# Attention: the sine table asked for behind the exponential, 1/M moved into the key-value mask, the output projection added in one instruction

### Which function is being tuned?

```
def _phi(x, rf, m):
    norms_sq = sum(x * x, axis=-1)
    proj = einsum('bhtd,md->bhtm', x, rf)
    scale = exp(-norms_sq * 0.5) / sqrt(m)
    return concatenate([cos(proj), sin(proj)], axis=-1) * scale

Q, K, V = heads(x @ wq.T), heads(x @ wk.T), heads(x @ wv.T)
Qf, Kf = _phi(Q, rf, m), _phi(K, rf, m)
KV    = einsum('bhnd,bhnv->bhdv', Kf, V)
QKV   = einsum('bhnd,bhdv->bhnv', Qf, KV)
K_sum = sum(Kf, axis=2)
Z     = maximum(einsum('bhnd,bhd->bhn', Qf, K_sum), 1e-6)
out   = (QKV / Z) @ wo.T          # x = x + out, after a layer norm of x ahead of it
```

### What does the change do?

On ScalarE, a sine of one column is issued directly behind the exponential of L747. On GpSimd, the mask that selects each head's block of the key-value product is filled with 1/M in place of 1. VectorE no longer writes the scaled copy of the query's exponential: it reads the exponential itself, which now has a buffer for each parity of the group, and its wait for the exponential moves from the features' part to the tail's. The projection's result is added to x in one instruction of 128x512 in place of four of 128x128.

```diff
--- before.py
+++ after.py
@@ -288,10 +288,8 @@
         att_t = w2t[:, :, :].rearrange("p f c -> p (f c)")
         xrt = q_t_mem[:, :, :].rearrange("p q n -> p (q n)").bitcast(F32)
         kvm = q_split_mem[:, :, :, :].rearrange("p q t n -> p (q t n)").bitcast(F32).rearrange("p (a j v) -> p a j v", a=4, j=NJ)
-        nrm, scl = [order_key[:, e * NE // 2:(e + 1) * NE // 2, :] for e in range(2)]
-        q_scale = [masked[:, e * NE // 4:(e + 1) * NE // 4, :] for e in range(2)]
-        nrm, scl = [mem.rearrange("p e (t h) -> p (e t) h", h=2 * H) for mem in (nrm, scl)]
-        q_scale = [mem.rearrange("p e (t h) -> p (e t) h", h=H) for mem in q_scale]
+        nrm, *scl = [mem.rearrange("p e (t h) -> p (e t) h", h=2 * H)
+                     for mem in (masked[:, 0:NE // 2, :], order_key[:, 0:NE // 2, :], order_key[:, NE // 2:NE, :])]
         zq = eq[:, 0:3 * GT * H // NT, :].rearrange("p (n e) (t h) -> p n (e t) h", n=3, h=H)
 
         ln = {w: [norms[k][name][0] for name in ("stats", "mv", "var", "neg_mean", "rstd", "shift")] for w, k in ("hx", "ta")}
@@ -431,7 +429,7 @@
             g = nc.gpsimd
             step = Steps(pool, pool_steps)
 
-            m = [step.mark(g.memset(ident[:, :], 0.0)), step.mark(g.memset(kv_mask[:, :, :], 1.0)),
+            m = [step.mark(g.memset(ident[:, :], 0.0)), step.mark(g.memset(kv_mask[:, :, :], 1.0 / M)),
                  step.mark(g.memset(head_mask[:, :], 1.0))]
             g.memset(half_pi[:, :], HALF_PI)
             g.memset(ones_f, 1.0)
@@ -610,10 +608,10 @@
                     pool.wait_ge(S["scale"], b.n())
                     g.tensor_tensor(vk[b.q][:, 0, :, :].rearrange("p t (h d) -> p t h d", h=H),
                                     v_sb.rearrange("p t (h d) -> p t h d", h=H),
-                                    scl[:, :, H:2 * H].unsqueeze(3).broadcast_to([P, GT, H, DH]), ALU.mult)\
+                                    scl[b.q][:, :, H:2 * H].unsqueeze(3).broadcast_to([P, GT, H, DH]), ALU.mult)\
                         .then_inc(S["vk"], 1)
                     g.tensor_copy(vk[b.q][:, 1, :, :].rearrange("p t (h d) -> p t h d", h=H),
-                                  scl[:, :, H:2 * H].unsqueeze(3).broadcast_to([P, GT, H, DH])).then_inc(S["krep"], 1)
+                                  scl[b.q][:, :, H:2 * H].unsqueeze(3).broadcast_to([P, GT, H, DH])).then_inc(S["krep"], 1)
                 if n < 0:
                     for s in range(2):
                         pool.wait_ge(scattered[s], 16 * GT * (NB // 2))
@@ -744,7 +742,8 @@
                     normalise("t", l_, lambda t: row_buf[l_.off % 3][:, t:t + 1, 0:C], "xf")
                 if feat:
                     act.wait_ge(S["nrm"], b.n())
-                    a(scl[:, :, :], nrm[:, :, :], ACT.Exp, scale=-0.5).then_inc(S["scale"], 1)
+                    a(scl[b.q][:, :, :], nrm[:, :, :], ACT.Exp, scale=-0.5).then_inc(S["scale"], 1)
+                    a(half_tanh[1][:, 0:1], half_pi[:, :], ACT.Sin)
                 if tail:
                     act.wait_ge(S["num_psum"], t_.n())
                     a(num_s, T_A[:, :].rearrange("p (t c) -> p t c", t=GT), ACT.Copy)
@@ -1315,10 +1314,8 @@
                 r = None
                 if late:
                     dve.wait_ge(S["wo_psum"], l_.n())
-                    for t in range(GT):
-                        rows_t = x_all[:, l_.tile() + t, :]
-                        ins = v.tensor_tensor(rows_t, rows_t, T_B[:, t * P:(t + 1) * P], ALU.add)
-                    ins.then_inc(S["wo_used"], 1)
+                    x_l = x_all[:, l_.tile():l_.tile() + GT, :]
+                    v.tensor_tensor(x_l, x_l, T_B[:, :].rearrange("p (t c) -> p t c", t=GT), ALU.add).then_inc(S["wo_used"], 1)
                 if late:
                     dve.wait_ge(S["wo_used"], l_.n())
                     l_tok = aggregate("t", stats_of("t", l_))
@@ -1374,13 +1371,13 @@
                 r = choose_next(0, r)
                 if feat:
                     tok = round_(b, 3)
-                    dve.wait_ge(S["scale"], b.n())
                 r = choose_next(1, r)
                 if tail:
 
+                    dve.wait_ge(S["scale"], t_.n())
                     dve.wait_ge(S["numt_psum"], t_.n())
                     zz = T_B[:, :].rearrange("p (t h d) -> p t h d", t=GT, h=H)[:, :, :, 0]
-                    t_tok = MARK(v.tensor_tensor(zq[:, 0, :, :], zz, q_scale[t_.q][:, :, :], ALU.mult))
+                    t_tok = MARK(v.tensor_tensor(zq[:, 0, :, :], zz, scl[t_.q][:, :, 0:H], ALU.mult))
                     r = choose_next(2, r)
                     step.after(t_tok)
                     t_tok = MARK(v.tensor_scalar(zq[:, 1, :, :], zq[:, 0, :, :], 1e-6, None, ALU.max))
@@ -1391,10 +1388,8 @@
                     step.after(t_tok)
                     t_tok = MARK(v.reciprocal(zq[:, 2, :, :], zq[:, 1, :, :]))
                     r = choose_next(5, r)
-                    if feat:
-                        v.tensor_scalar(q_scale[b.q][:, :, :], scl[:, :, 0:H], 1.0 / M, None, ALU.mult)
                     step.after(t_tok)
-                    t_tok = MARK(v.tensor_tensor(zq[:, 0, :, :], zq[:, 2, :, :], q_scale[t_.q][:, :, :], ALU.mult))
+                    t_tok = MARK(v.tensor_tensor(zq[:, 0, :, :], zq[:, 2, :, :], scl[t_.q][:, :, 0:H], ALU.mult))
                     r = choose_next(6, r)
                     if feat:
                         absolute(b, 3)
```

### What did one profiled run look like?

How to read it: one execution, slowest core, us unless ns; L and a number is a source line. 1 busy time by engine, 2 the same in 40 slices (tenths; PEclk the granted TensorE clock), 3 DMA queues, 4 the chain that set the end, 5 groups by cost and what they waited for, 6 DMA issues and landing times.

```text
span 704.6 us, 11280 instructions
## 1 busy us (share of the span) xinstructions
PE 538.7 (76%) x3698; PEld 395.3 (56%) x3698; DVE 451.6 (64%) x1665; ACT 362.3 (51%) x590; POOL 396.2 (56%) x503
## 2 busy tenths in 40 slices
PE   1769888884289999944689988898853299999940
PEld 1326445442079999933445665666433079999940
DVE  7878999864434545424789898998934434546416
ACT  2457666642045455513988797888622035455510
POOL 5223777876667777651223165465654657777640
PEclk9979999997599999976999999999975599999985
DMA  6994110011124433423220132011000123433319
GB/s 199 419 427 171 35 36 31 32 42 37 46 65 120 126 114 102 127 75 67 31 31 5 27 58 46 21 47 33 32 28 27 46 65 116 130 113 101 99 48 347
DMA packets 33728, 65.54 MB, mean 93 GB/s; under 512 B 7689, under 2 KB 17169, under 8 KB 31633
## 3 DMA queue, kind: packets, MB, share of 16 engines
q0 software_dynamic: 13024, 29.41, 15.3%
q1 hardware_dynamic: 20656, 35.55, 13.9%
HBM read 28.45 MB, written 36.49 MB: 92 GB/s over the span
## 4 chain that ended last, share of the span: by engine, by line
PE 32%; DVE 8%; ACT 6%; issue 4%; POOL 3%; DMA 2%; SPq 1%; POOLq 0%; DVEq 0%
PE TB L1480 8%; PE TA L1703 4%; PE F L1471 2%; PE F L1473 2%; PE F L1472 2%; POOL xs_dram L487 2%; PE F L1646 2%; PE TA L1673 2%; PE TA L1466 2%; PE TB L1673 2%; PE TB L1736 1%; PE F L1616 1%; DVE x_all L1320 1%; DVE stats_a L1252 1%; DMA features<-y_dram 1%
## 5 line engine op out<-in xcount | busy, mean ns | idle before, releaser
L545 POOL DMA_INDIRECT y_dram<-pair,scatter_idx x128 | 124.7, 974 | 57.7 <-issue 40.6
L1480 PE MATMUL TB<-ew,hid 128*128 128x128 f32 x1024 | 119.6, 275 | 0.0
L1480 PEld LDWEIGHTS TB<-ew,hid 128*128 128x128 f32 x1024 | 116.9, 192 | 0.3 <-ACT hid L704 0.3
L704 ACT ACTIVATE hid<-F 128x1024 f32<-128x1024 f32 x64 | 65.7, 1026 | 84.3 <-PE F L1473 84.1
L839 DVE CAST xt_part<-TA 128x512 fp32r<-128x512 f32 x32 | 22.1, 692 | 100.0 <-PE TA L1466 100.0
L487 POOL DMA_INDIRECT xs_dram<-features,slot_idx x64 | 66.3, 1036 | 22.5 <-issue 22.5
L487 POOL DMA_INDIRECT xs_dram<-row_buf,slot_idx x64 | 64.7, 1011 | 20.3 <-issue 20.3
L1471 PE MATMUL F<-xt_part,ew_part 128*128 128x512 f32 x128 | 53.0, 414 | 3.0 <-DVE xt_part L840 3.0
L1473 PE MATMUL F<-xt_part,ew_part 128*128 128x512 f32 x128 | 50.4, 394 | 0.0
L1472 PE MATMUL F<-xt_part,ew_part 128*128 128x512 f32 x128 | 49.9, 389 | 0.0
L1518 PE MATMUL F<-w1k,identb 128*128 128x512 bf16 x179 | 48.3, 412 | 0.0
(11 more groups left out here) (316 smaller groups left out, 1283.7 us busy)
## 6 DMA issues: line engine op xcount, KB each, us to landing
xs_dram<-features SPq DMA_DIRECT2D x16, 1056.0 KB, 23.7
ew<-in_L_ffn_W SPq DMA_DIRECT2D x32, 256.0 KB, 3.6
features<-y_dram SPq DMA_DIRECT2D x16, 256.0 KB, 5.3
x_all<-y_dram POOLq DMA_DIRECT2D x14, 256.0 KB, 4.6
x_all<-in_L_attn_a_x SPq DMA_DIRECT2D x8, 256.0 KB, 5.7
y_dram<-pair,scatter_idx POOLq DMA_INDIRECT x128, 2.2
out_dram<-x_all SPq DMA_DIRECT2D x8, 256.0 KB, 6.0
xs_dram<-features,slot_idx POOLq DMA_INDIRECT x64, 2.3
```

The source lines that it names most:

```text
L545: g.indirect_dma_start(y_dram[:, :], bass.IndirectOffsetOnAxis(scatter_idx[s][:, t:t + 1], 0), expert_out[s][:, t, :], None).then_inc(scat ...
L704: a(hid[s][:, 2 * half:2 * half + 2, :], F[:, 2 * half:2 * half + 2, :], ACT.Gelu).then_inc(eh_ready, 1)
L1480: ins = mm(dst[:, t * P:(t + 1) * P], hidden(c, t), w(c), start=(t == 0 and c == 0 and not onto), stop=(t == GT - 1 and c == 3))
```

### What were the times without the change?

| | |
|---|---|
| median of 3 runs | 705.28 us (704.09 to 707.02) |
| the profiled execution, its own time | 706.31 us |
| its span in the profile | 704.6 us, mean granted clock of TensorE 0.901 |
| busy: TensorE, VectorE, ScalarE, GpSimd | 538.7, 451.6, 362.3, 396.2 us |
| the chain that ended last, by engine | PE 32%, DVE 8%, ACT 6%, issue 4%, POOL 3%, DMA 2% |
| its pieces at L1703, L1673 (two tiles), L1320 | 4%, 2% and 2%, 1% of the span |

### Faster or slower?

Run time went down by 0.85%.

| | before | after |
|---|---|---|
| median of 20 executions each | 706.75 us (704.09 to 710.88) | 701.3 us (696.24 to 704.58) |
| ratio to before, 95% interval | | 0.9915 (0.9895 to 0.9934) |
| the profiled execution, its own time | 706.31 us | 697.97 us |
| its span, mean granted clock | 704.6 us, 0.901 | 696.1 us, 0.910 |

The kernel became 0.85% faster. The ratios and their intervals here are taken over all executions and are not quotients of the two medians (that would be 0.9923 for this one). The profiled execution of after is one of the quick ones of its twenty: seven executions at a mean clock of 0.909 or 0.910 took 696.2 to 698.8 us, six at 0.900 or 0.901 took 702.5 to 704.6 us. So its 8.5 us beside the profile of before are more than the typical gain.

What follows compares the result with a forecast made beforehand. VectorE was taken to limit the gain, with steps at clock 0.93 bound by ScalarE and TensorE. Terms 3.6, 0.6, 1.1, 1.1 and 0.4 less 0.3 made 6.5 us off 705.3: 698.8 us, range 695.5 to 702.5.

Steps and rivals of the forecast that it cites:

- the sine table would load in ScalarE's wait behind the exponential: Attention steps, ScalarE: the load fills the 1.07 us idle before the copies, taking 1.0 to 1.1 us off the product's chain.
- VectorE bounds a full-clock step: Attention steps at full clock: VectorE, 21.75 us busy in 23.4 us, limits them; they gain only 0.2 and 0.1 us.
- the three slow steps lose 1.2 us each: Attention steps at clock 0.93, bound by ScalarE and TensorE: each falls from 24.4 to about 23.1 us.
- the term of 3.6 us: Part of the forecast gain: three attention steps at clock 0.93, 1.2 us each.
- The way to the other side: Attention: closer TensorE work lowers full-clock steps' clock, product 5.4 us for 3.7; four such losses and more, ending at 706 us.
- the first step with a tail gains 1.1 us: First attention step having a tail: the table load also stands behind the copies there, so it gains 1.1 us.
- The last step with features and the draining steps: End of the attention pipeline: 1.1 us from the last features step, 0.4 us from the addition in two draining steps.
- the start of the sum: Whole kernel: the 705.3 us from which the forecast gain of 6.5 us was taken.

### Why was the prediction right in its number and wrong in a step?

The main cause of the measured 0.9915 is TensorE's granted clock. Before, TensorE waited 1.4 us or a little more ahead of the key-value product of each middle step of the attention, and in three of the five middle steps of the profile (from the first to the sixth addition of the projection to x) the clock fell from 2.4 to 1.2 GHz in the product. The product then took 5.3 us and not 3.66 us, and the step 24.2 to 24.4 us and not 23.1 to 23.5 us. The change takes the wait away, and in the profile the clock stays. With five unused products put into that wait in the kernel of before, and the table load left where it was, the kernel took 701.36 us for 706.37 us beside it (0.994, 0.992 to 0.996), and the five steps gained 4.4 us, where the change gains 5.75 us. The rest of the gain goes with the shorter work on VectorE: without the sine but with that work the kernel was 0.9963 of before.

- That the sine table would load in ScalarE's wait behind the exponential, and take 1.0 to 1.1 us off the way to the product, held. In the five steps the product starts 10.8 to 11.6 us behind the addition to x where it started 12.1 to 12.6 us behind it before. With the sine alone added to the kernel of before it was 11.0 to 11.7 us.
- That VectorE bounds a full-clock step, so that such a step gains only by VectorE's shorter work, held, and so did the size: 0.3 us a step was forecast (0.2 for the addition, 0.1 for a multiply that takes 0.18 us in the trace of before). From the kernel with the wait filled to the one with the wait filled and VectorE's shorter work, the five steps went from 115.13 to 113.92 us, 0.24 us each. The whole kernel does not show this step by itself: 701.36 us and 702.15 us, ratios 0.994 and 0.9952.
- That the three slow steps lose 1.2 us each and fall to about 23.1 us, because the product starts earlier, is the step that failed. They lost 2.0, 1.8 and 1.5 us, to 22.2, 22.5 and 22.9 us, so the term of 3.6 us measured 5.25 us. The reason was wrong: the clock of 0.93 was taken as a given of those steps. With the product left at its late place and the wait filled they took 22.6 to 23.1 us. With the load hidden and the product held to its late place, the steps at clock 0.93 took 24.0 to 24.5 us again and the kernel 707.11 us. Beside the filled wait the earlier start is worth 0.2 us in the five steps together (113.92 against 113.75 us), and nothing that shows in a step by itself. What it is worth in the whole kernel is less well known: the changed kernel with its sine left out and the wait filled took 702.15 us and the changed one as it is 701.3 us, with intervals of the ratio that just meet. Whether an earlier start would help a step whose clock is low all the same wasn't seen: no middle step of the changed kernel had one.
- The way to the other side, a clock that falls because TensorE's work is set closer, did not come in the profile, where the sign was the other one: all eight products took 3.66 us. That is an execution at a mean clock of 0.910. Those of the changed kernel at 0.900 were not profiled, so where their clock falls is open.
- That the first step with a tail gains 1.1 us held: 1.03 us up to the first addition. There the load itself was on the chain.
- The last step with features and the draining steps were sized at 1.1 and 0.4 us; the profile shows 3.0 us together. This size is weak, as the stretch takes anything from 37.95 to 40.9 us in the profiles of the eight kernels.
- 698.8 us was forecast, 701.3 us measured. Of these 2.5 us, 1.45 us is the start of the sum: it went from 705.3 us, the median of three executions, and the twenty gave 706.75 us. The gain itself was forecast as 6.5 us, and measured as 5.45 us between the medians and 8.5 us between the two profiles. That the total came so near is in part luck: the middle steps gained more than their terms, and two things that the sum did not have took some away. One is time given back before the attention: the additions behind the first experts end the wait for their data at 320.40 us instead of 318.67 us. The other is that the clock still falls in many executions: those of the changed kernel at a mean clock of 0.900 or 0.901 took 702.5 to 704.6 us, those at 0.909 or more 696.2 to 698.8 us.

The time given back lies in VectorE's first casts. Timeline of before, VectorE, then GpSimd:

```profile
6.35 0.20 DVE L807 CAST hid<-q_rest 128x64 bf16<-128x64 f32 x1
6.46 0.19 DVE L808 CAST hid<-q_rest 128x64 bf16<-128x64 f32 x1
6.56 0.17 DVE L809 CAST hid<-wanted 128x4 bf16<-128x4 f32 x1
...
7.10 1.71 DVE L814 CAST hid<-q_rest 128x64 bf16<-128x64 f32 x1
```

```profile
6.72 1.85 POOL L462 MEMSET features<- 128x2112 f32 x1
```

And of after, the same:

```profile
6.38 2.13 DVE L807 CAST hid<-q_rest 128x64 bf16<-128x64 f32 x1
6.50 2.03 DVE L808 CAST hid<-wanted 128x4 bf16<-128x4 f32 x1
...
8.90 1.67 DVE L813 CAST hid<-q_rest 128x64 bf16<-128x64 f32 x1
```

```profile
6.47 1.85 POOL L460 MEMSET features<- 128x2112 f32 x1
```

A cast that meets GpSimd's fill of 1.85 us ends some 0.2 us behind it. Before, the first three casts came just ahead of the fill and only the next ones were caught. After, two of the first three were caught, and those behind them again, among GpSimd's small fills. From there on the profile of after is late by about the same amount, 1.75 us at VectorE's first SCALAR_TENSOR_TENSOR (15.27 and 13.52 us), 1.78 us at a later one (121.11 and 119.33 us) and 1.73 us at the attention. The Trainium skill, page SBUF — State Buffer, section Who interferes with whom, says that a VectorE instruction in a two-port mode (a cast can be one) and GpSimd exclude each other for a whole instruction, and that the one issued first goes first. The trace agrees on the exclusion for the first stall, 2.13 us for a cast that takes 0.20 us alone. It does not show the order: the cast that stood has its start 0.09 us ahead of the fill's. All four profiled kernels with the sine show the double stall and start the attention at 319.7 to 321.9 us; the four without it show one stall and start at 318.4 to 318.9 us. What moves the casts by that tenth of a microsecond was not tried and stays open, and so does what it costs in the medians.

### What carries over to other kernels?

Where TensorE waits a microsecond or two in each step of a pipeline, compare the durations of one and the same group of matmuls over the steps before you cost the wait: 3.66 and 5.3 us for the same 64 matmuls say that the wait is paid by the clock. The clock is then part of what the change moves, and no constant of the step. The quick test is to leave the wait and fill it with matmuls that nobody reads: if the time comes back, the gain was the clock's, and the chain behind the wait may have had slack all along. Look at the steps in the profile as well: one median of eleven executions did not tell two variants here apart that differed by 0.24 us a step. With the clock up, the next bound (here VectorE, busy 21.5 of 23 us) decides, and only work taken from it counts.

### What did the runs show of the hardware?

- With a wait of TensorE of 1.1 to 1.7 us ahead of the key-value product the granted clock fell in some steps and not in others of the same execution, with the work around it unchanged (in the kernel of before 24.3 and 23.1 us for the step). With 1.24 us of bf16 products in the wait, all eight products kept 3.66 us; 0.34 us of wait was left ahead of six of them, 2.04 and 1.07 us ahead of the first two.
- The kernel of before with that wait filled had the highest clocks of all: eleven executions at a mean clock of 0.909 to 0.915, nine of them within 700.5 to 702.6 us. The changed kernel's twenty were at 0.900 to 0.910 and spread over 8.3 us.
- A table load costs ScalarE 1.28 us and nothing more that the trace shows, and copies between the exponential and the sine need none of their own: the three copies behind the sine's load ran without another load.
- Two casts of 0.2 us, a tenth or two of a microsecond later beside GpSimd's fill, stood until it was through, and the profile was 1.7 us late from there to the attention.
